# Attention stage: input and context transposed in row quarters, a batch's work reordered, query and key products spread over two slots of each batch

## What was changed

The transposes of the input and of the context become twelve transposes of 32 rows by 128 columns each in place of three of 128 by 128. They write four score banks, in the halves that the transposed probabilities use (the input in the part of w = 0, the context in that of w = 1). The bank that they leave free becomes a second bank for the query and key products, and the values and the output share one. TensorE's order in a step becomes: scores, context, value product, context transposes, first slot of query and key passes, input transposes, output product, probability transposes, second slot of passes. The 54 passes of a group are cut at 7, 13, 21, 27, 34, 40 and 48: six in each first slot, seven or eight in each second slot. ScalarE's and VectorE's orders and some waits follow.

```diff
     N_PROD = 2 * KC
-    FIRST_PROD = (0, 2, 3, 5)
-    SECOND_PROD = {0: 1, 2: 4}
+    N_UNIT = N_PROD * KC * 3
+    A_CUTS = ((7, 13), (21, 27), (34, 40), (48, N_UNIT))
+    B_CUTS = ((13, 21), (27, 34), (40, 48), (0, 7))
...
-        p_qk = ctx.enter_context(nc.psum_tensor("b_p_qk", [128, NT], F32))
+        p_qk = [ctx.enter_context(nc.psum_tensor(f"b_p_qk{p}", [128, NT], F32)) for p in range(2)]
...
-        p_x = ctx.enter_context(nc.psum_tensor("b_p_x", [128, 512], F32))
-        p_o = ctx.enter_context(nc.psum_tensor("b_p_o", [128, 512], F32))
+        p_vo = ctx.enter_context(nc.psum_tensor("b_p_vo", [128, 512], F32))
...
-        def t_bank(j):
-            if j.static and j.no < PERIOD:
-                return (p_o, p_c, score_bank(0), score_bank(1))[j.no - GB][:, 0:D]
-            return p_x[:, 0:D]
+        def quarters(w):
+
+            return p_sp[:, :, 1, w, 0:KC * 32].rearrange("p t (k n) -> p k t n", k=KC)
+
...
+        def t_source(j):
+            if j.no < PERIOD:
+                bank = (p_qk[1], p_c, score_bank(0), score_bank(1))[j.no - GB]
+                return by_chunk(bank[:, 0:D])
+            return quarters(0)
...
+        def units(n, slot):
+
+            group = n.over(GB) + 1
+            if slot == "a":
+                first, last = A_CUTS[n.sub]
+                first = 0 if n.no == 0 else first
+            else:
+                group += n.sub == GB - 1
+                first, last = B_CUTS[n.sub]
+            return (group, first, last) if 1 <= group < n_batch // GB and n.no >= 0 else None
+
+        def products_done(n, slot):
+            made = units(n, slot)
+            if made is None:
+                return []
+            group, first, last = made
+            return [(group, p) for p in range(N_PROD) if first < (p + 1) * KC * 3 <= last]
...
                 def step(n):
-                    j = n.plus(-1)
-                    if group_exists(j) and j.sub in SECOND_PROD:
-                        keep_product(j, SECOND_PROD[j.sub])
+                    for group, p in products_done(n.plus(-1), "b"):
+                        keep_product(group, p)
+                    j = n.plus(-3)
+                    if j.exists:
+                        act.wait_ge(s_cT, j.no + 1)
+                        act.activation(by_chunk(cT_hi[:, :]), quarters(1), ACT.Copy).then_inc(s_cT_hi, 1)
                     j = n.plus(-4)
                     if j.exists:
                         act.wait_ge(s_y, j.no + 1)
...
                     j = n.plus(8)
                     if j.exists:
                         input_hi(j)
-                    j = n.plus(-3)
-                    if j.exists:
-                        act.wait_ge(s_cT, j.no + 1)
-                        act.activation(cT_hi[:, :], p_o[:, 0:D], ACT.Copy).then_inc(s_cT_hi, 1)
+                    for group, p in products_done(n, "a"):
+                        keep_product(group, p)
                     j = n.plus(-1)
                     if j.exists:
                         act.wait_ge(s_pT, j.no + 1)
...
                         exps(n, 0)
-                    if group_exists(n):
-                        keep_product(n, FIRST_PROD[n.sub])
-                    if n.exists:
                         exps(n, 1)
...
                         for w in range(W):
                             logits(n, w)
                         row_max(n, 0)
+                    l = n.plus(4)
+                    if l.exists:
+                        values(l)
+                    j = n.plus(-3)
+                    if j.exists:
+                        dve.wait_ge(s_cT_hi, j.no + 1)
+                        dve.tensor_tensor(by_chunk(cT_lo[:, :]), quarters(1), by_chunk(cT_hi[:, :].bitcast(F32)),
+                                          ALU.subtract).then_inc(s_cT_lo, 1)
                     j = n.plus(-2)
                     if j.exists:
                         sums = by_head(p_c[:, 0:H * VC], VC)
...
                         input_lo(j)
-                    if n.exists:
-                        row_max(n, 1)
-                    j = n.plus(-3)
-                    if j.exists:
-                        dve.wait_ge(s_cT_hi, j.no + 1)
-                        dve.tensor_tensor(cT_lo[:, :], p_o[:, 0:D], cT_hi[:, :].bitcast(F32), ALU.subtract).then_inc(s_cT_lo, 1)
                     j = n.plus(-4)
                     if j.exists:
                         dve.wait_ge(s_sq, j.no + 1)
                         dve.tensor_scalar(mean_sq[:, :], sum_sq[j.odd][:, :], 1.0 / D, RMS_EPS,
                                           ALU.mult, ALU.add).then_inc(s_ms, 1)
-                    l = n.plus(4)
-                    if l.exists:
-                        values(l)
-                    if j.exists:
-                        dve.wait_ge(s_rms, j.no + 1)
-
-                        wait(dve, s_x2, j.no)
-                        dve.scalar_tensor_tensor(out=z[:, :], in0=y[j.odd][:, :], scalar=r_rms[:, 0:1], in1=rows[:, 1, :],
-                                                 op0=ALU.mult, op1=ALU.mult).then_inc(s_z, 1)
+                    if n.exists:
+                        row_max(n, 1)
                     j = n.plus(-3)
                     if j.exists:
                         dve.wait_ge(s_xbo, j.no + 1)
                         dve.wait_ge(s_o, j.no + 1)
-                        dve.tensor_tensor(y[j.odd][:, :], p_o[:, 0:D], x_bo[j.odd][:, :], ALU.add).then_inc(s_y, 1)
+                        dve.tensor_tensor(y[j.odd][:, :], p_vo[:, 0:D], x_bo[j.odd][:, :], ALU.add).then_inc(s_y, 1)
+                    j = n.plus(-4)
+                    if j.exists:
+                        dve.wait_ge(s_rms, j.no + 1)
+
+                        wait(dve, s_x2, j.no)
+                        dve.scalar_tensor_tensor(out=z[:, :], in0=y[j.odd][:, :], scalar=r_rms[:, 0:1], in1=rows[:, 1, :],
+                                                 op0=ALU.mult, op1=ALU.mult).then_inc(s_z, 1)
...
+                    pe.wait_ge(s_t_lo, min(n.no + PERIOD, n_batch))
...
-                def product(n, p):
-                    wait(pe, s_qk_sb, prods_before(n, p))
-                    to = (n.over(GB) + 1) if n.static else n.off // GB + 1
-                    a, c = divmod(p, KC)
...
+                def query_key_passes(n, slot):
+
+                    made = units(n, slot)
+                    if made is None:
+                        return
+                    group, first, last = made
+                    if first == 0:
+                        pe.wait_ge(s_t_lo, (group + 1) * GB)
+                    x_hi, x_lo = xT_hi[group % 2], xT_lo[group % 2]
+                    for u in range(first, last):
+                        p, step_of = divmod(u, KC * 3)
+                        k, which = divmod(step_of, 3)
+                        if step_of == 0:
+                            wait(pe, s_qk_sb, group * N_PROD + p - 1)
+                        a, c = divmod(p, KC)
+                        w_hi, w_lo = ((wq_hi, wq_lo), (wk_hi, wk_lo))[a]
+                        c = slice(c * 128, (c + 1) * 128)
+                        w, xT = ((w_hi, x_hi), (w_hi, x_lo), (w_lo, x_hi))[which]
+                        mm = pe.matmul(p_qk[p % 2][:, :], w[:, k, c], xT[:, k, :], start=step_of == 0,
+                                       stop=step_of == KC * 3 - 1)
+                        if step_of == KC * 3 - 1:
+                            mm.then_inc(s_qk, 1)
 
                 def input_transposes(j):
                     pe.wait_ge(s_x[j.off % XR], j.over(XR) * 16)
...
                     for k in range(KC):
-                        mm = pe.transpose(t_bank(j)[:, k * 128:(k + 1) * 128], x_in[j.off % XR][:, k * 128:(k + 1) * 128],
-                                          ident[:, :])
+                        mm = pe.transpose((p_qk[1], p_c, score_bank(0), score_bank(1))[j.no - GB][:, k * 128:(k + 1) * 128],
+                                          x_in[j.off % XR][:, k * 128:(k + 1) * 128], ident[:, :])
...
+                def quarter_transposes(w, src):
+                    for k in range(KC):
+                        for part in range(T):
+                            r = slice(32 * part, 32 * part + 32)
+                            mm = pe.transpose(p_sp[:, part, 1, w, 32 * k:32 * k + 32], src[r, k * 128:(k + 1) * 128],
+                                              ident[r, r])
+                    return mm
...
                 def step(n):
                     if n.no == 0:
-                        pe.wait_ge(s_t_lo, PERIOD)
                         pe.wait_ge(s_v_sb, GB)
                     if n.exists:
...
                                                    v_sb[j.slot][:, h, :],
                                                    start=True, stop=True)
                         mm.then_inc(s_c, 1)
-                    j = n.plus(8)
+                    j = n.plus(4)
                     if j.exists:
-                        pe.wait_ge(s_v_sb, n.plus(3).no + 1)
```

(124 more changed lines are left out.)

## The program it belongs to

```python
q = split_heads(x @ wq + bq)
k = split_heads(x @ wk + bk)
v = split_heads(x @ wv + bv)
scores = jnp.einsum('bhqd,bhkd->bhqk', q, k) * scaling
scores = scores + attn_bias[:, None, :, :]
attn = jax.nn.softmax(scores, axis=-1)
ctx = jnp.einsum('bhij,bhjd->bhid', attn, v)
ctx = ctx.transpose(0, 2, 1, 3).reshape(b, n, d)
attn_out = ctx @ wo + bo
x = _rmsnorm(x + attn_out, alpha1, gamma1)
```

## Baseline

| what | value |
|---|---|
| time, median of 3 runs | 2386.84 us (2386.38 to 2387.33) |
| profiled execution, its own time | 2385.75 us |
| its span in the trace | 2384.0 us |
| TensorE matmul busy over the span | 2321.4 us (97%) |
| VectorE, ScalarE, GpSimd busy over the span | 63%, 48%, 45% |
| in the attention stage, 1100 to 1200 us: TensorE, VectorE, ScalarE, GpSimd busy | 100.00, 58.75, 60.23, 26.69 us |
| granted TensorE clock in that stretch | 1.00 of full speed |

### Profiler output for the unedited kernel

One profiled execution on the slowest core, in us unless ns is written; L12 is line 12 of the kernel. 1 busy time (PEld: TensorE's weight loads), 2 busy tenths in 40 slices (PEclk: granted clock), 3 DMA queues, 4 the chain that ended last, 5 costly groups with the idle time before them and its releaser, 6 DMA issues. The chain is left out here.

```text
span 2384.0 us, 54186 instructions
## 1 busy us (share of the span) xinstructions
PE 2321.4 (97%) x19488; PEld 2098.0 (88%) x19488; DVE 1510.1 (63%) x3759; ACT 1136.3 (48%) x2678; POOL 1068.0 (45%) x1201
## 2 busy tenths in 40 slices
PE   7999999999999998999999999699999999999997
PEld 6899999999999987888888888589999999999996
DVE  7777777777777764555555555645555555555555
ACT  5666666666666654666666666522222222222222
POOL 4866666666666651222222222323333433333434
PEclk9999999999999999999999999999999999999999
DMA  4111111111111112222222222411111111111110
GB/s 157 52 46 54 45 54 45 51 48 49 49 46 53 44 60 76 70 70 69 68 69 69 68 68 69 145 48 44 41 44 55 45 41 52 40 41 58 43 44 27
DMA packets 107190, 138.14 MB, mean 58 GB/s; under 512 B 12448, under 2 KB 103840, under 8 KB 107040
## 3 DMA queue, kind: packets, MB, share of 16 engines
q1 hardware_dynamic: 107040, 136.04, 18.2%
HBM read 98.25 MB, written 37.75 MB: 57 GB/s over the span
## 5 line engine op out<-in xcount | busy, mean ns | idle before, releaser
L1748 ACT ACTIVATE c_hid<-c_p_f,c_b_col 128x512 f32<-128x512 f32 x192 | 132.5, 690 | 511.2 <-PE c_p_f L1887 505.3
L1794 DVE CAST c_hid_hi<-c_hid 128x512 fp32r<-128x512 f32 x192 | 105.4, 549 | 316.7 <-ACT c_hid L1748 316.7
L1904 PE MATMUL c_p_f<-c_w_hi,c_hid_hi 128*128 128x384 f32 x768 | 258.9, 337 | 4.3 <-DVE c_hid_lo L1796 4.3
L443 POOL TENSOR_TENSOR a_hlr_lo<-a_hlr,a_hlr_hi 128x384 fp32r<-128x384 f32 x256 | 256.9, 1025 | 12.2 <-ACT a_hlr_hi L572 12.2
L1905 PE MATMUL c_p_f<-c_w_lo,c_hid_hi 128*128 128x384 f32 x768 | 258.9, 337 | 0.0
L1906 PE MATMUL c_p_f<-c_w_hi,c_hid_lo 128*128 128x384 f32 x768 | 257.7, 336 | 0.0
L1885 PE MATMUL c_p_f<-c_xT_hi,k_w_hi 128*128 128x512 f32 x576 | 232.7, 404 | 1.2 <-DVE c_xT_lo L1780 1.2
L1696 POOL TENSOR_TENSOR c_r_rms<-c_mean_sq,k_exponent 128x1 f32<-128x1 f32 x64 | 49.2, 769 | 406.4 <-DVE c_mean_sq L1813 406.4
L1887 PE MATMUL c_p_f<-c_xT_hi,k_w_lo 128*128 128x512 f32 x576 | 227.6, 395 | 0.0
L1886 PE MATMUL c_p_f<-c_xT_lo,k_w_hi 128*128 128x512 f32 x576 | 226.2, 393 | 0.0
L450 POOL TENSOR_TENSOR a_rstd<-a_var,k_exponent 128x1 f32<-128x1 f32 x128 | 70.3, 549 | 257.2 <-ACT a_normed L579 256.1
(11 more groups left out here) (298 smaller groups left out, 7053.3 us busy)
## 6 DMA issues: line engine op xcount, KB each, us to landing
x_scratch<-k_x_out SPq DMA_DIRECT2D x128, 192.0 KB, 2.3
c_x_in<-x_scratch SPq DMA_DIRECT2D x32, 768.0 KB, 4.6
a_xT_in<-in_x_T_dram SPq DMA_DIRECT2D x64, 192.0 KB, 2.4
k_x_ring<-in_x_dram SPq DMA_DIRECT2D x64, 192.0 KB, 2.9
k_x_ring<-x_scratch SPq DMA_DIRECT2D x64, 192.0 KB, 2.6
b_x_res<-x_scratch SPq DMA_DIRECT2D x64, 192.0 KB, 3.0
out_dram<-c_o_out SPq DMA_DIRECT2D x64, 192.0 KB, 1.9
a_adj_in<-in_adj_dram SPq DMA_DIRECT2D x64, 64.0 KB, 1.8
```

The source lines that it names most:

```text
L443: pool.tensor_tensor(hlr_lo[:, m, :], hlr[:, m, :], hlr_hi[:, m, :].bitcast(F32), ALU.subtract).then_inc(done, 1)
L1748: act.activation(hid[:, :], p_f1[par][:, :], ACT.Silu, bias=b1_col[:, f:f + 1]).then_inc(s_silu, 1)
L1794: dve.tensor_copy(hid_hi[par][:, :], hid[:, :]).then_inc(s_hid_hi, 1)
L1904: pe.matmul(p_f2[b][:, 0:D], hid_hi[par][:, c], w2_hi[:, f, :], start=(f == 0), stop=False)
```

## On the chip

The edit cost 1.7% of the run time.

The changed kernel takes 2426.5 us (median of four runs, 2425.9 to 2428.8) beside 2386.6 us of the kernel before: a ratio of 1.017, with a 95% interval from 1.0152 to 1.0187. It is slower by 40 us.

What follows compares the result with a forecast made beforehand. TensorE, never waiting in the attention stage, was taken as the bound. Per batch: -0.34 us transposes, +0.51 boundaries, +0.1 to 0.15 drain and wait, about +0.3; times 64 batches 19 us, giving 2406 us, range 2372 to 2430.

Steps and rivals of the forecast that it cites:

- TensorE sets the pace and nothing waits: Attention stage: TensorE never waits, 100.0 of 100 us, while VectorE and ScalarE are busy under 60 and 61 us.
- spreading the query and key passes buys nothing: Attention stage: query and key products stay at 13.5 matmuls a batch; spreading them evenly gains nothing while nobody waits.
- The gain of 0.34 us a batch from smaller transposes: Input and context transposes: 0.80 us a batch removed, two groups of twelve quarters at 0.23 us each added, 0.46.
- 0.1 to 0.15 us of its own: Quarter groups: added per batch for drain that the scaling leaves out and the input's quarters waiting for the context's low part.
- The price of three more ways in and out: Boundaries between small work and wide matmuls: three more entries and exits, 0.17 us a pair, 0.51 us a batch.
- The sum of +0.3 us a step: Attention batch step: +0.17 us from transposes and boundaries, plus 0.1 to 0.15 us for drain and wait.
- The wait of the input's quarters for the context's low part: Input transposes: the low part must pass ScalarE and VectorE within six wide matmuls, about 1.4 us.
- the multiplication of one steady step by 64 batches: Whole attention stage: about +0.3 us a batch, times 64 batches, gives 19 us more.
- only what TensorE issues can move the end: Attention stage: only TensorE's instructions and what stands between them can move the end; a step averages 9.8 us.
- The way in which it could have been faster: Boundaries: wide matmuls hide small ones' weight loads, 0.34 us a batch stay, 22 us, 2365 us; faster by over 0.2%: 0.24.

## Looking back

### Why the prediction had the direction and missed the size

The main cause, shown: the change cuts TensorE's small-tile work in each batch from one run into four, and each run between wide matmuls costs time beside its instructions: 0.09 to 0.10 us ahead of it, 0.12 us inside it and 0.10 us behind it. A steady step, batches 8 to 56, grew from 9.840 to 10.251 us without waits of TensorE. With the input's quarter transposes moved directly ahead of the context's, so that three runs are left of the four and all quarter transposes are kept, the step fell to 9.941 us; with the input and context transposes back at full size at the same places it fell to 9.907 us. The second cause, also shown: in the new order the last eight steps of the stage, which have no query and key passes left, wait longer: from the scores of batch 60 to the feed-forward stage 60.96 us pass in place of 45.62. With only those steps in the old order (and their context transposes at full size in a free bank) that stretch took 46.40 us and the kernel 2412.4 us in place of 2426.5, and with both, full-size transposes at the new places and the old order at the end, 2392.5 us, beside 2388.6 us of the kernel before on that chip.

- That TensorE sets the pace and nothing waits held in the steady steps: 100.00 of 100 us busy in both kernels, from 1100 to 1200 us.
- That spreading the query and key passes buys nothing held: the steps went from 8.80 and 10.88 us in turn to 10.14 and 10.36, and with the spread kept but full-size transposes the mean is 9.907 us, not below the 9.840 of before.
- The gain of 0.34 us a batch from smaller transposes was too large. A group of twelve was scaled from one of thirty-two, 0.23 us; it takes 0.31. The gain is 0.80 - 0.62 = 0.18 us. The missing 0.16 us is the part of a run's time that does not shrink with the number of transposes; for it, together with a wait, the forecast had added 0.1 to 0.15 us of its own.
- The price of three more ways in and out was forecast at 0.51 us, and measured at 0.58. The sum of +0.3 us a step should have been +0.41 (-0.34, +0.58 and +0.16 us make +0.40): some 7 us over 64 batches.
- The wait of the input's quarters for the context's low part, which the forecast had feared, did not come in the steady steps; none is logged there.
- The step that failed is the multiplication of one steady step by 64 batches, behind the sentence that only what TensorE issues can move the end. It does not hold where a stage runs out of work that can be issued while copies are made. From the scores of batch 60 on, where no query and key passes are left, TensorE was idle for 24.2 us in place of 16.3 and ran its matmuls at a mean granted clock of 0.75 in place of 0.99; that stretch alone costs 15.3 us, and only some 1.2 us for its four batches stood for it in the forecast. The new waits there are those for ScalarE's copy of the probabilities, 7.6 us in place of none. The first eight steps cost 6.5 us, 3.2 more than eight steady steps would, with two waits of 1.2 us for the low part of the input, which are absent where the input's quarters stand directly ahead of the context's. So 19 us were forecast and 40 came: 2426.5 us lies inside the stated range, near its upper end of 2430, but no term of the sum led there.
- The way in which it could have been faster, that the boundaries between small tiles and wide matmuls cost nothing, did not happen; each has its longer gap in the timeline.

On the boundary, the Trainium skill, "TensorEngine Tiling (Array Packing)", section "Key Properties", states: "Mode switching requires drain: Changing tiling mode (not just tile) drains the TensorE". The traces agree: twelve, sixteen, twenty-four and thirty-two quarters take 0.31, 0.37 to 0.38, 0.50 and 0.62 us up to the next wide matmul, which is 0.0155 us for each and 0.12 to 0.13 us that don't depend on their number; small tiles start 0.09 to 0.10 us later behind a wide matmul than another wide one does, full-size transposes not later (0.17 us). From the scores, on tiles of 32 rows, to the context, on tiles of 32 columns, it is 0.34 us (1206.13 to 1206.47 us in the changed kernel) where two groups of scores are 0.22 apart (1205.91 to 1206.13). That all of the 0.12 us is the change of mode was not taken apart.

Why the changed kernel's last steps could not simply keep the old order: the transposed context now lies in the same columns of the same banks that the probabilities' transposes overwrite, so those have to come behind VectorE's read of it. The section "Gotcha 1: PSUM Pressure" of the same page of the Trainium skill says that different row tiles write to different PSUM banks; this program does so, each quarter of the rows into a bank of its own. The kernel with the old order at the end uses a full-size transpose into one free bank there. A quarter transpose into one bank was not tried.

What stays open: the 2.5 us before the first scores are a difference between single traces and were not followed. Of the 3.3 us that the feed-forward stage gave back, 2.0 come in its first 30 us, where the granted clock was higher in the changed kernel (0.74 over 13 us and then 1.00, beside 0.63 over 12 us and then 0.91). What lowers the clock at the end is not settled: more idle time is not enough, since 16.3 us of it went with 0.99 in the kernel before and 14.8 us with 0.86 with the old order put back. How much comes from the gaps' lengths and how much from their places was not taken apart.

### What to carry to other kernels

Count the changes between small tiles and wide matmuls in a loop before counting instructions: here each run of 32-row tiles between wide matmuls cost 0.31 us beyond its own instructions (0.09 ahead, 0.12 inside, 0.10 behind), more than the 0.19 us that the work of twelve transposes takes. Small tiles belong together in one run; where that can't be had, three full-size transposes were cheaper between wide matmuls than twelve quarters, 0.33 against 0.51 us. And price the last steps of a pipeline on their own: a new order is only as good there as what is left to fill its waits.

### What the hardware showed that was not expected

- Three full transposes cost 0.25 us amid wide matmuls but 0.38 and 0.42 us amid small tiles, so the timeline of the kernel before made them look dearer than they are between wide matmuls, where the change put the quarters.
- The share of busy time stayed 97% in a kernel 40 us slower: all of a step's 0.41 us lies in longer distances between starts, which the busy share counts as work.
- The granted clock followed the order of the work: 0.99 in the last steps before, 0.75 after, 0.86 with the old order of these steps put back, 0.91 with full-size transposes everywhere as well, 0.72 with full-size transposes in the new order (stretches of 44 to 64 us, means of the levels 1.2 and 2.4 GHz). In the changed kernel it was 0.66 already from 1532 to 1538 us, behind a wait of 1.19 us; with the old order put back it was 1.00 up to 1550 us. In the slow parts wide matmuls of 384 columns started 0.32 us apart in place of 0.18.
